# Four selective-scan layers on one core: the skip term D*u moved from the merge to the scan stage, on TensorE

### What does this kernel compute?

```python
xz = x @ in_proj_w.T;  xpart, z = split(xz)
xc = silu(conv(xpart) + conv_b)
xs = stack([x_hw, x_wh, x_hw[::-1], x_wh[::-1]])       # four orders of xc, 4096 long
dts, Bs, Cs = split(x_proj_w @ xs)
delta = softplus(dt_proj_w @ dts + dt_proj_b);  A = -exp(A_logs)
def step(h, inp):                                       # 16 states per channel
    h = exp(d_t[..., None] * A) * h + (d_t * u_t)[..., None] * b_t
    y = einsum('bkdn,bkn->bkd', h, c_t)
ys = scan(step) + Ds * xs                               # the skip term D*u
y = ys[:, 0] + ys[:, 2, :, ::-1] + (columns of ys[:, 1] + ys[:, 3, :, ::-1])
y = (layernorm(y) * gamma + beta) * silu(z)             # the last layer: y * silu(z) alone
return y @ out_proj_w.T
```

### What was edited?

Per tile and half, TensorE adds `diag(D) @ u` into `psy` in the reduce of the tile's unit 5, with a diagonal of D per direction and tile, loaded with every chunk's weights (in the reversed order of u for backward directions). The load of the next chunk's u and weights waits for that reduce of the chunk whose buffers it overwrites. The merge no longer loads u, and its sum over D is gone: VectorE adds the two row directions itself, GpSimd pairs the column directions only, and the ring of loads has four slots. In the softplus the correction is made with the other sign, so that the identity serves in place of its negative.

```diff
+        dd = ring("dd", 2, (P, TILES, P))
...
                     C, k = chunk_and_direction(i, q)
+                    sp.dma_start(dd[q][:], W["dd"][k]).then_inc(sem["x_full"], 16)
                     sp.dma_start(u[q][:], useq[C].rearrange("t q l -> q t l")).then_inc(sem["x_full"], 16)
...
                     if n == LOAD_AT:
+
+                        sp.wait_ge(sem["reduced"], C0 * UNITS + (q * UNITS + H_RING + REDUCE_LAG - (TILE_UNITS - 1 - SKIP_AT)))
                         load(I, Q)
...
-                    mm = pe.matmul(psc[:, HALF[a]], T["less" if term == 2 else "ident"][:, :],
+                    mm = pe.matmul(psc[:, HALF[a]], T["ident"][:, :],
...
                         pe.wait_ge(sem["y_copied"], C0 * TILES + (v // TILE_UNITS + 1))
+                    if v % TILE_UNITS == SKIP_AT:          # SKIP_AT = 5
+
+                        q, t = v // UNITS % BODY_CHUNKS, v // TILE_UNITS % TILES
+                        order = slice(None, None, -1) if backward(q) else slice(None)
+                        for cols in HALF:
+                            pe.matmul(psy[:, cols], dd[q][:, t, :], u[q][:, t, order][:, cols], start=False, stop=False,
+                                      skip_group_check=True)
                     first = 2 * GROUP * (pair_of(v) % 2)
...
-                    act.activation(excess[:], excess[:], ACT.Identity, bias=T["minus_one"][:, 0:1])\
+                    act.activation(excess[:], excess[:], ACT.Identity, bias=1.0, scale=-1.0)\
...
-    DEPTH = 3
+    DEPTH = 4
...
-                    if w == "row":
-                        sp.dma_start(ub[s][:], u_v[0, pair, c, t]).then_inc(job_in[s], 16)
...
-                    if K > 1:
-                        dve.wait_ge(sem["paired"], count * JOBS + (j + 1))
+                    if w == "col":
+                        dve.wait_ge(sem["paired"], count * COLS + cols_to(j))
                     else:
                         dve.wait_ge(job_in[s], count * (16 * per_slot[s]) + 16 * loads[j])
...
-                        dve.scalar_tensor_tensor(out=acc[:, c * CH:(c + 1) * CH], in0=ub[s][:],
-                                                 scalar=dsum[:, t:t + 1], in1=ya[s][:], op0=ALU.mult,
-                                                 op1=ALU.add).then_inc(sem["total_step"], 1)
+                        here = acc[:, c * CH:(c + 1) * CH]
+                        if K > 1:
+                            dve.tensor_tensor(here, ya[s][:], yb[s][:], ALU.add).then_inc(sem["total_step"], 1)
+                        else:
+                            dve.tensor_copy(here, ya[s][:]).then_inc(sem["total_step"], 1)
                         return
...
                 def pair_up(count, j):
 
-                    if K == 1:
+                    if jobs[j][0] == "row":
                         return
```

More of the change, by code:

```diff
@@ L74 @@
 DU_AT, Y_STORE = 4, 1
+SKIP_AT = 5
 DELTA_OUT_AT, DU_OUT_AT = (3, 4), (4, 7)
@@ L868, in _ @@
                 sp.wait_ge(sem["y_stored"], 16 * (NC * TILES + 2))
-                sp.wait_ge(sem["x_full"], 64 * (NC + 1))
+                sp.wait_ge(sem["x_full"], 80 * (NC + 1))
                 sp.wait_ge(sem["na_in"], 16 * (NC + 1))
@@ L905, in project_x @@
                     if a == 0 and s == 0:
-                        pe.wait_ge(sem["x_full"], C * 64 + 64)
+                        pe.wait_ge(sem["x_full"], C * 80 + 80)
                     mm = pe.matmul(psc[0:96, HALF[a]], wx[q][:, s, :], u[q][:, s, HALF[a]],
@@ L1270, in delta_u @@
                     pool.wait_ge(sem["delta_ready"], i * BODY_TILES + (T_ + 1))
-                    pool.wait_ge(sem["x_full"], i * (64 * BODY_CHUNKS) + 64 * (T_ // TILES + 1))
+                    pool.wait_ge(sem["x_full"], i * (80 * BODY_CHUNKS) + 80 * (T_ // TILES + 1))
                     if T_:
@@ L1309, in merge_stage @@
     assert not (last and norm)
-    names = ("w_in job_in0 job_in1 job_in2 paired total_step dsum x_in x_free gate_in0 gate_in1 "
+    names = ("w_in job_in0 job_in1 job_in2 job_in3 paired total_step x_in x_free gate_in0 gate_in1 "
              "centred_full squared copied var_full rooted inverted spread normed affine gated "
@@ L1320, in merge_stage, with cols_to @@
         ops.append((ops[-1] if ops else 0) + (2 if w == "col" and kind == "snake" else 1))
-        per_slot[j % DEPTH] += 1 if w == "col" and K > 1 else 0
-        per_slot[j % DEPTH] += 1 if w == "col" else (3 if K > 1 else 2)
+        per_slot[j % DEPTH] += 2 if K > 1 else 1
         loads.append(per_slot[j % DEPTH])
     OPS = ops[-1]
+    COLS = sum(w == "col" for w, t, c in jobs)
+    def cols_to(j):
+        return sum(w == "col" for w, t, c in jobs[:j + 1])
     assert JOBS % DEPTH == 0
@@ L1330, in merge_stage @@
         sem = stage_semaphores(nc, ctx, names)
-        job_in = [sem["job_in0"], sem["job_in1"], sem["job_in2"]]
+        job_in = [sem[f"job_in{j}"] for j in range(DEPTH)]
         gate_in = [sem["gate_in0"], sem["gate_in1"]]
@@ L1337, in merge_stage @@
         yb = [sb(f"yb{j}", [P, CH]) for j in range(DEPTH)]
-        ub = [sb(f"ub{j}", [P, CH]) for j in range(DEPTH)]
         total = [sb(f"total{j}", [P, TILES, L]) for j in range(2)]
@@ L1341, in merge_stage @@
         wo = sb("wo", [P, TILES * DM])
-        ds = sb("ds", [P, TILES * K])
-        dsum = sb("dsum", [P, TILES])
         lng, lnb = (sb(n, [P, TILES]) for n in ("lng", "lnb"))
@@ L1358, in merge_stage @@
         y_v = yseq.rearrange("(k p c) t q l -> k p c t q l", p=PAIRS, c=NCH)
-        u_v = useq.rearrange("(k p c) t q l -> k p c t q l", p=PAIRS, c=NCH)
         def residual(dve, p, c):
@@ L1406, in store_tokens @@
                                      ob[:, b]).then_inc(sem["out_stored"], 16)
-                for dst, name in ((wo, "wo"), (ds, "ds"), (lng, "lng"), (lnb, "lnb"), (centre_by, "centre"),
+                for dst, name in ((wo, "wo"), (lng, "lng"), (lnb, "lnb"), (centre_by, "centre"),
                                   (average_by, "average"), (spread_by, "spread")):
@@ L1507, in _ @@
                 pe.sem_inc(sem["spread"], 1)
-                pe.wait_ge(sem["w_in"], 112)
+                pe.wait_ge(sem["w_in"], 96)
                 with pe.Fori(0, PAIRS // 2) as i:
@@ L1556, in _ @@
                 act.sem_inc(sem["copied"], 1)
-                act.wait_ge(sem["w_in"], 112)
+                act.wait_ge(sem["w_in"], 96)
                 if not norm and not last:
@@ L1619, in _ @@
                 dve.sem_inc(sem["out_stored"], 32)
[L1620 to L1623, removed]
+                dve.wait_ge(sem["w_in"], 96)
                 for j in range(JOBS):
@@ L1679, in build @@
 def build(nc, args, out, layers=(0, 1, 2, 3)):
-    names = ("win", "convw", "convb", "wx", "wdt", "bdt", "a_log", "ds", "lng", "lnb", "wo")
+    names = ("win", "convw", "convb", "wx", "wdt", "bdt", "a_log", "dd", "lng", "lnb", "wo")
     shared = {k: args[k] for k in ("pick", "centre", "average", "spread")}
@@ L1694, in build @@
         for name, shape, dt in (("ident", [P, P], F32), ("group", [DM, DM], F32),
-                                ("eps", [P, 1], F32), ("minus_one", [P, 1], F32), ("zeros", [P, 2 * TILES * NS], F32),
-                                ("less", [P, P], F32), ("less_bf", [P, P], BF16), ("fold", [P, GROUP], F32)):
+                                ("eps", [P, 1], F32), ("zeros", [P, 2 * TILES * NS], F32),
+                                ("less_bf", [P, P], BF16), ("fold", [P, GROUP], F32)):
             T[name] = ctx.enter_context(nc.sbuf_tensor(f"t_{name}", shape, dt))
@@ L1710, in _ @@
                 dve.memset(T["zeros"][:], 0.0).then_inc(filled, 1)
-                dve.memset(T["minus_one"][:], -1.0).then_inc(filled, 1)
                 dve.wait_ge(loaded, 48)
-                for name in ("less", "less_bf"):
-                    dve.tensor_scalar(T[name][:], T["ident"][:], -1.0, None, ALU.mult).then_inc(filled, 1)
-                dve.wait_ge(filled, 5)
+                dve.tensor_scalar(T["less_bf"][:], T["ident"][:], -1.0, None, ALU.mult).then_inc(filled, 1)
+                dve.wait_ge(filled, 3)
         setup_stage(nc, T, W, layers, neg_a)
@@ L1789, in layer_arrays @@
     per_dir = lambda a: np.stack([tiles(a[k]) for k in range(K)])
+    diagonal = np.zeros((K, P, TILES, P), np.float32)
+    for i, d in enumerate(np.moveaxis(per_dir(dsk.reshape(K, DI)), 1, 0)):
+        diagonal[:, i, :, i] = d
     arrays = {
@@ L1795, in layer_arrays @@
         "a_log": by_quads(per_dir(al.reshape(K, DI, NS))),
-        "ds": tiles(dsk.reshape(K, DI).T).reshape(P, -1),
+        "dd": diagonal,
         "lng": tiles(w["lng"]), "lnb": tiles(w["lnb"]),
```

### Where does the old version spend its time?

How to read it: one execution, slowest core, us unless ns; L and a number is a source line. 1 busy time by engine, 2 the same in 40 slices (tenths; PEclk the granted TensorE clock), 3 DMA queues, 4 the chain that set the end, 5 groups by cost and what they waited for, 6 DMA issues and landing times. The chain is left out here.

```text
span 36521.8 us, 335475 instructions
## 1 busy us (share of the span) xinstructions
PE 26890.5 (74%) x76784; PEld 7510.4 (21%) x76784; DVE 33315.6 (91%) x18007; ACT 18989.0 (52%) x23286; POOL 31312.7 (86%) x7984
## 2 busy tenths in 40 slices
PE   5777777777766777777777766777777777766777
PEld 2111111111122111111111112111111111112114
DVE  6999999999977999999999977999999999976993
ACT  4555555555534555555555534555555555534551
POOL 1999999999962999999999961999999999974993
PEclk7888888888878888888888878888888888877885
DMA  4666666666675666666666675666666666676665
GB/s 154 172 174 173 174 174 173 173 171 174 173 237 175 173 172 174 172 173 173 172 171 173 172 233 173 174 171 173 173 174 172 172 173 172 172 240 183 174 174 178
DMA packets 2428244, 6486.11 MB, mean 178 GB/s; under 512 B 704848, under 2 KB 849616, under 8 KB 2416336
## 3 DMA queue, kind: packets, MB, share of 16 engines
q1 hardware_dynamic: 2426576, 6471.86, 66.8%
HBM read 3070.92 MB, written 764.47 MB: 105 GB/s over the span
## 5 line engine op out<-in xcount | busy, mean ns | idle before, releaser
L1263 POOL TENSOR_TENSOR h<-h,c 128x2048 f32<-128x2048 f32 x4992 | 20775.3, 4178 | 571.6 <-DVE h L1063 423.3
L1063 DVE TENSOR_TENSOR_SCAN h<-decay,state,slot 128x1024 f32<-128x1024 f32 x6240 | 14647.7, 2347 | 832.8 <-issue 44.8
L969 PE MATMUL psy<-h,t_fold 128*32 128x512 f32 x40000 | 11405.6, 749 | 0.0
L899 PE MATMUL slot<-bc,pick 96*128 96x512 bf16 x12496 | 4654.1, 461 | 7571.8 <-DVE h L1059 5930.6
L1059 DVE TENSOR_TENSOR_SCAN h<-slot,state,made 128x1024 f32<-128x1024 f32 x3744 | 8565.8, 2327 | 8.8 <-ACT slot L1102 8.8
L1284 POOL TENSOR_TENSOR made<-du,b 128x2048 f32<-128x2048 f32 x1872 | 7804.1, 4169 | 723.6 <-DMA b<-bcdram 723.6
L1102 ACT ACTIVATE decay<-delta,na 128x1024 f32<-128x1024 f32 x6248 | 7066.8, 1145 | 1706.0 <-DVE h L1063 1519.0
L1037 DVE TENSOR_TENSOR slot<-du,slot 128x1024 f32<-128x1024 f32 x6240 | 7534.5, 1207 | 281.6 <-PE slot L899 254.8
L1102 ACT ACTIVATE slot<-delta,na 128x1024 f32<-128x1024 f32 x3744 | 4177.0, 1116 | 4262.3 <-DVE h L1063 4255.1
L969 PEld LDWEIGHTS psy<-h,t_fold 128*32 128x32 f32 x40000 | 2290.1, 130 | 8286.4 <-issue 7772.2
L899 PEld LDWEIGHTS slot<-bc,pick 96*128 96x128 bf16 x12496 | 776.8, 102 | 13297.0 <-DVE h L1059 9058.9
(11 more groups left out here) (111 smaller groups left out, 19226.2 us busy)
## 6 DMA issues: line engine op xcount, KB each, us to landing
delta<-delta SPq DMA_DIRECT2D x10048, 128.0 KB, 2.6
du<-du SPq DMA_DIRECT2D x10048, 128.0 KB, 2.9
b<-bcdram SPq DMA_DIRECT2D x7520, 128.0 KB, 2.9
c<-bcdram SPq DMA_DIRECT2D x6720, 128.0 KB, 2.9
u<-useq SPq DMA_DIRECT2D x212, 1536.0 KB, 6.7
yseq<-ybuf SPq DMA_DIRECT2D x624, 512.0 KB, 3.0
ya<-yseq SPq DMA_DIRECT2D x420, 512.0 KB, 4.4
yb<-yseq SPq DMA_DIRECT2D x360, 512.0 KB, 5.3
```

Of the source, the lines that this page charges most:

```text
L899: mm = pe.matmul(slot[s % 2][:, cols], pick[:, rows_of, :], bc[q % 2][:, cols], start=True, stop=True)
L969: mm = pe.matmul(psy[rows, cols], T["fold"][:, :], h[v % H_RING][:, c, cols], start=(v % QUADS == 0), stop=(v % QUADS == QUADS - 1), skip_ ...
L1063: dve.tensor_tensor_scan(out, decay[s % DECAY_RING][:, order], slot[s % 2][:, order], first, ALU.mult, ALU.add).then_inc(sem["h_ready"], 1)
L1263: pool.tensor_tensor(both[:, :, 0:CH], both[:, :, 1:], c4[g][:, order].unsqueeze(1).broadcast_to((P, 2, CH)), ALU.mult)\
```

### How long did it take before?

| | |
|---|---|
| median of three runs | 36543.74 us (36541.12 to 36548.06) |
| profiled execution: its own time | 36523.66 us |
| its span in the profile | 36521.8 us |
| VectorE (DVE) busy | 33315.6 us, 91% |
| GpSimd (POOL) busy | 31312.7 us, 86% |
| TensorE (PE) matmuls busy | 26890.5 us, 74% |
| ScalarE (ACT) busy | 18989.0 us, 52% |
| granted TensorE clock, mean | 0.814 of full speed |
| DMA | 6486.11 MB, mean 178 GB/s |

### What was predicted before the run?

VectorE and GpSimd together were taken to bound the scans, loads and GpSimd's adds the merges. 36544 less 330 (three merges) less 20 (causal merge) plus 50 (scan) gave 36244 us, range 36080 to 36480.

### Faster or slower?

Change in run time: -0.42%.

The changed kernel takes 36389.88 us (median of six runs, 36380.04 to 36400.75) against 36545.38 us before (six runs): ratio 0.9958, 95% interval 0.9948 to 0.9968. That is faster by 155 us, inside the predicted range, with half of the predicted gain of 300 us. The profiled execution has a span of 36378.3 us against 36521.8, 143.5 us less, and a mean granted TensorE clock of 0.848 against 0.814.

What follows compares the result with a forecast made beforehand.

Steps and rivals of the forecast that it cites:

- The skip matmuls are hidden in TensorE's slack: Scan: 1248 added matmuls, 0.76 ms plus weight loads, nearly all hidden behind VectorE's work; 50 us for the rest and diagonals.
- The strongest rival: Scan: TensorE issues in order, so the new pair delays the next slots' fills, 760 us in full; 36950 us, slower 0.09.
- Each of three merges loses 100 to 134 us: Four-direction merges of about 740 us, bound by loads: 60 loads of 512 KB fewer each; 110 us taken each.
- The reading of the 0.89 DMA share: First merge: DMA busy 0.89 at 317 GB/s in the first pair's fill, 0.69 at 235 later, so loads bind.
- VectorE's work limits the gain: Merges: VectorE's remaining work holds the gain to 110 us each, 330 us for three.
- GpSimd and VectorE lose work and contention: Merges: GpSimd loses 60 adds of 2830 ns each merge; VectorE's 2228 and 3452 ns operations meet less contention; no separate gain.
- About 20 us in the causal merge: Causal merge: saves about 20 us, its first twelve loads of u.

### Why was the prediction right in its direction and too high in its gain?

The main cause of the outcome: the four merge stages became shorter by 209 us and the four scan stages longer by 66, by the two traces, and so the kernel went from 36545 to 36390 us. (A scan is taken to the end of its last instruction, and the merge from there.) The merges' gain has three parts, by kernels that differ in one of them: 65 us by the traces from the adds (GpSimd no longer pairs the rows, VectorE adds them itself), 120 us from the 240 loads of u that fell away, 24 us from the fourth slot. The medians of the whole kernels give 98 us for the loads and 26 for the slot, and some 95 for the adds (29 us less in all, with scans that are 66 longer), so which of the first two is the larger is not settled.

- *The skip matmuls are hidden in TensorE's slack; 50 us for them and their loads.* Right that nearly all is hidden, too low in size: the scans took 66 us more, of 1816.7 us for which the matmuls kept TensorE busy. That this came near 50 is in part luck, since some 44 us of idle time that have nothing to do with the matmuls went from the scans as well. Without the two matmuls per tile, but with the diagonals still loaded, the scans took 44 to 49 us less. What delay they caused stood at the third and the ninth step of a tile, and behind the pair of a chunk's first tile VectorE waited no longer than before. The rest came with the chunk's weights, which landed 1.2 us later behind the diagonals: TensorE's projection of the next chunk's u waited 85.6 us for them where it had waited 6.2, which showed as 41 to 50 us of VectorE's idle time at one step in each chunk.
- *The strongest rival, the pair shown in full and 36950 us.* It did not happen: VectorE's wait for slots grew by 88 us in the whole run, from 254.8 to 342.9. Its price was also too low as it was worked out, since each of these matmuls has two records: the like matmuls of the softplus sum, busy 1215.1 us for 628 tiles, make 1.2 ms for 624, where the prediction took 0.76 ms.
- *Each of three merges loses 100 to 134 us, since 31.5 MB fewer are loaded at 317 to 235 GB/s; 110 us each.* This is the step that failed. The merges lasted 783 to 824 us where 740 were taken, and the three lost 57.9, 63.2 and 62.8 us. The bytes were priced as if every load stood on the path. With the loads of u put back, and all else equal, a four-direction merge took only 30 to 36 us more: 31.5 MB at a third of the price in the forecast. The reading of the 0.89 DMA share was right for the fill, where the loads cost 13 to 16 us of a merge, and was carried over to a stage where it holds only there and in the bands at a border between pairs, 9 to 15 us. In the middle of a pair the engines set the length of the bands, of 512 columns each, and not the loads: in the first merge mostly 15 to 16 us before, mostly 12.7 after, and mostly 12.7 with the loads of u back as well.
- *VectorE's work limits the gain; GpSimd and VectorE lose work and contention.* This was named as a side effect, and was worth 22 to 27 us in each of the three merges by the traces, not much less than the loads. VectorE's row operation went from 2228 to 1326 ns, while the column operation, which still runs beside GpSimd's adds, stayed at 3.5 us. Before, the 108 row operations that ran beside no GpSimd operation took 1182 to 1286 ns, and the 132 that ran beside one up to 4539 ns (up to 3466 beside its adds alone, more beside its multiply by the gate). The Trainium skill, in "SBUF — State Buffer", section "SBUF: two separate sides", says that VectorE with two inputs in SBUF and GpSimd exclude each other at a shared port for whole instructions; these durations agree with that. No run here tells the lost work from the lost contention.
- *What the forecast did not see is what kept the merges long.* At each border between pairs the queue of loads waits for the last residual (up to 28.6 us) and the landing of its store (up to 13.5 us), the DMA engines stand at 0.25 for 40 us, and then all loads come at once at 304 GB/s. That stretch looked the same before, with 79 and then 312 GB/s. Issuing the next pair's first loads ahead of the store took 117 us off the merges, 34 to 38 us in each of the first three.
- *About 20 us in the causal merge, by its first twelve loads of u.* It lost 24.7 us; u loaded or not made 24.1 of it.

So the gain was forecast some 145 us too high: by the traces 146 us in the three merges (330 against 184) and 16 in the scans, less 5 in the causal merge; the profiled executions differ by 143.5 us where the medians differ by 155, which takes off the other 12.

### What carries over to other kernels?

Bytes divided by bandwidth are the price of a load only in the stretches where the DMA engines are full and somebody waits; split a stage into its fill, its middle and its borders and price each by what ends the wait there. A stage with a mean DMA share of 0.7 can be an average of a full burst and an idle queue, and then the order in which one queue waits and issues is worth as much as the bytes. Work for an engine that idles behind a slower one can be nearly free; look for the step in which the slower engine has the most work before it needs the result, and at what the new operand's load delays.

### What did the runs show of the hardware that was not expected?

The matmuls that were added did not add to TensorE's busy time. In the same 6000 us of the first scan, before, after, and with the change but without the skip matmuls (each a window of 3000 to 9000 us; busy us and instructions of TensorE's matmuls, its weight loads, VectorE, ScalarE and GpSimd, then the granted clock, DMA share and GB/s):

```profile
3000.00:9000.00 6000.00, 4580.56 (x13242) 1173.90 (x13242) 5838.24 (x3150) 3336.95 (x4162) 5787.33 (x1454) 0.82 0.68 173
```
```profile
3000.00:9000.00 6000.00, 4551.75 (x13683) 1306.09 (x13682) 5818.29 (x3138) 3322.75 (x4149) 5766.37 (x1449) 0.86 0.67 174
```
```profile
3000.00:9000.00 6000.00, 4564.99 (x13202) 1171.99 (x13198) 5821.59 (x3139) 3319.10 (x4152) 5769.11 (x1450) 0.82 0.68 174
```

441 records of matmuls more, and 28.8 us less of busy time: the granted clock went from 0.82 to 0.86, and back to 0.82 without the pair. The clock is granted at two levels, 0.5 and 1.0 (1.2 and 2.4 GHz). Its mean while VectorE scans a given step of a tile, over all scan stages (worked out from the traces):

```
step           0    1    2    3    4    5    6 ...
before        0.69 0.86 0.53 0.69 0.95 0.98 1.00
after         0.69 0.96 0.88 0.94 0.96 0.77 0.91
without pair  0.68 0.86 0.53 0.69 0.95 0.97 1.00
```

The pair runs while VectorE is in step 0, at the end of TensorE's work for the tile before; the steps 1 to 3 that follow it rose, and step 5 fell. With it the reduce's matmuls fell from 749 ns to 671 on the page, and the first matmuls of the softplus sum, most of which run in step 5, rose from 607 to 820. The Trainium skill, in "TensorE: Matmul & The Clock Gate", Part 1, tells of a gate that sets this clock by how busy the array has lately been; the traces agree, with 0.814 for the whole kernel before and without the pair, and 0.848 with it.
